# A graph network layer on one core: the pick of the destination parts moved to the head of TensorE's step

## The chip, the cores and the metric

The kernel runs on one core of a Trainium2 chip. The metric is the device time in microseconds (us). TensorE multiplies matrices, VectorE and ScalarE work on rows of 128 partitions, GpSimd issues the gathers (indirect DMAs) here, and SyncE issues the plain loads. The engines run side by side, each through its own instructions in order, and wait for each other by semaphores.

## The reference

Four blocks follow each other on 6250 nodes of 256 numbers; each adds its result to `x`. The change touches the first one alone, an attention over 100000 edges of 8 types, sorted by destination:

```python
h_all = jnp.einsum('nf,rof->rno', x, W).reshape(r, n, h, d)
h_src = h_all[edge_type, src]
h_dst = h_all[edge_type, dst]
scores = jnp.einsum('ehd,hd->eh', h_src, attn_src) + jnp.einsum('ehd,hd->eh', h_dst, attn_dst)
scores = jnp.where(scores > 0, scores, NEG_SLOPE * scores)
amax = jnp.maximum(jax.ops.segment_max(scores, dst, num_segments=n), 0.0)
w = jnp.exp(scores - amax[dst])
w = w / (jax.ops.segment_sum(w, dst, num_segments=n) + 1e-12)
out = jax.ops.segment_sum(h_src * w[..., None], dst, num_segments=n)
```

With 8 heads of 32 numbers, a row of an edge has 256 numbers and 8 score parts. The other blocks are a routed network of 32 experts, a second graph block and one of 8 experts with two per row.

## The kernel before

`relation_rows` computes all rows of the first block and stores them in a table in DRAM (`h_tab`, 264 numbers a row). The stage of this study is the one behind it, `attend0`. It walks over the sorted edges in 110 steps (`STEPS0`). A step has 4 groups of 256 edges (`SG`), that is 8 gathers of 128 rows (`ST`), and a window has 4 steps (`WS0`). A group belongs to one block of 128 destination nodes.

All loops over steps are written out when the program is built, so each engine has one long list of instructions, and the order of the calls below is the order on the engine.

- GpSimd gathers the rows of step n into a ring of 8 steps (L785). For a slot that is in use it waits for `summed`, until TensorE has summed the step 8 before.
- ScalarE makes two one-hot arrays from local row numbers: `hotT` for step n + 2 (`turn`, L820 and L824; for a buffer it waits for `picked`, two steps back) and `hot` for step m + 1 (`one_hot`, L831 and L836). In a turning step it takes the exponentials (L843).
- TensorE in iteration n: `pick(n + 1)` (L1031) multiplies `hotT` with the destination parts of the step's four blocks, 8 matmuls of 64 columns. Which blocks they are it reads from a packed word by a register load (`unpacked`). It waits for `turned` and for `kept_ok` of two steps back. `total(m, j)`, j from 0 to 3, with m = n - 5 (`LAG`), sums the weighted rows of a group (L1042, 2 matmuls of 264 columns). It waits for `hot_ok` and for the messages of its half, `msg_ok`. Each total counts up `summed`.
- VectorE in iteration n: adds totals 2 and 3 of the step before to the nodes (`add`, L904), masks the pick (`keep`, L875) between the two, multiplies rows with weights (`messages`, L897, two halves), reduces (L880), adds totals 0 and 1, and adds the score (`add_src`, L887).
- Each fourth iteration is a turning one: TensorE transposes the scores of the window (`turn_scores`, L1048), VectorE takes maxima forward and backward (L915, L919), TensorE turns the row ends (`turn_ends`, L1053), VectorE links them (L932, L933) and makes carries (L937), TensorE turns these (`turn_carry`, L1059), VectorE goes under the maximum (L953, L955), ScalarE takes the exponential and TensorE turns the weights (`turn_weights`, L1065). Messages of the next step need these weights. The iteration behind a turning one is a fading one: `spread_fade` (L1072) spreads a factor with which VectorE rescales one block.

The record of a matmul in single precision has two entries, so 8 matmuls stand as x16.

Of the kernel before, what the change touches and what calls it, by code (L numbers as in the profile page):

```python
# [30 lines left out]
STEPS0 = -(-GROUPS0 // SG)  # L31
# [100 lines left out]
def col(ap, start, size=1):  # L132

    out = ap[:, start:start + size] if isinstance(start, int) else ap[:, bass.ds(start, size)]
    if size == 1 and len(ap.shape) > 2:
        names = " ".join("abcd"[: len(ap.shape) - 2])
        out = out.rearrange(f"p o {names} -> p (o {names})")
    return out
# [596 lines left out]
def attend0(nc, a, k):  # L735

    with Stage(nc, "sum") as s:
# [39 lines left out]
        @block.gpsimd  # L778
        def _(pool):
            nc.gpsimd.memset(zero[:, :], 0.0).then_inc(zero_ok, 1)  # L780
            for n in range(STEPS0):
                if n >= RING:
                    pool.wait_ge(summed, (n - RING + 1) * SG)
                for t in range(n * ST, (n + 1) * ST):
                    nc.gpsimd.indirect_dma_start(ring[:, t % (RING * ST), :], None, k.h_tab,  # L785
                                                 bass.IndirectOffsetOnAxis(k.edge_row[:, t:t + 1], 0)).then_inc(gathered[n % RING], 16)
# [236 lines left out]
        @block.tensor  # L1023
        def _(pe):
            def pick(n):
                b = unpacked(nc, PE, k.blocks[0:1, n:n + 1], BITS, SG, NT - 1)
                pe.wait_ge(turned, n + 1)
                if n >= 2:
                    pe.wait_ge(kept_ok, n - 1)
                for u in range(ST):  # L1030
                    last = nc.tensor.matmul(pick_b[n % 2][:, u * R * H0:(u + 1) * R * H0], hotT[:, n % 2, u, :], col(k.dst_half, b[u // G]), start=True, stop=True)  # L1031
                last.then_inc(picked, 1)

            def total(m, j):
                g = m * SG + j
                pe.wait_ge(hot_ok, m + 1)
                pe.wait_ge(msg_ok, m * 2 + j // 2 + 1)
                if g >= SG:
                    pe.wait_ge(added, g - SG + 1)
                for u in range(G):  # L1040
                    t = j * G + u
                    last = nc.tensor.matmul(sum_b[j][:, 0:W0], hot[:, m % 2, t, :], ring[:, m % RING * ST + t, :], start=(u == 0), stop=(u == G - 1))  # L1042
                last.then_inc(summed, 1)

            def turn_scores(w):
                pe.wait_ge(scored, min((w + 1) * WS0, STEPS0))
                for j in range(G):
                    last = nc.tensor.transpose(side_b[:, j * P:(j + 1) * P], score[:, w % 2, j, :, :].rearrange("p g h -> p (g h)"), k.ident[:, :])  # L1048
                last.then_inc(score_ps, 1)

            def turn_ends(w):
                pe.wait_ge(seg_ok, w * 2 + 2)
                nc.tensor.transpose(side_b[0:1, 0:P], seg[:, GE - 1:GE], k.ident[:, :])  # L1053
                nc.tensor.transpose(side_b[0:1, P:2 * P], seg[:, 0:1], k.ident[:, :]).then_inc(ends_ps, 1)

            def turn_carry(w):
                pe.wait_ge(carry_ok, w + 1)
                for j in range(2):
                    last = nc.tensor.transpose(side_b[:, 2 * P + j:2 * P + j + 1], carry[:, j, :, :].rearrange("o c h -> o (c h)"), k.ident[0:1, 0:1])  # L1059
                last.then_inc(carry_ps, 1)  # L1060

            def turn_weights(w):
                pe.wait_ge(exp_ok, w + 1)
                for j in range(G):
                    last = nc.tensor.transpose(w_b[:, 0:GE].rearrange("p (g j h) -> p j g h", j=G, h=H0)[:, j], ex[:, j * P:(j + 1) * P], k.ident[:, :])  # L1065
                last.then_inc(w_ps, 1)

            def spread_fade(w, m):

                pe.wait_ge(less_ok, w + 1)  # L1070
                pe.wait_ge(hot_ok, m + 1)
                nc.tensor.matmul(side_b[:, GAIN:GAIN + H0], hot[0:1, m % 2, 0, :], fade[0:1, :], start=True, stop=True).then_inc(gain_ps, 1)  # L1072

            pick(0)
            for n in range(STEPS0 + LAG):
                m, w = n - LAG, n // WS0 - 1
                adding = 0 <= m < STEPS0
                turning, fading = n % WS0 == 0 and 0 <= w < WIN0, n % WS0 == 1 and 0 <= w < WIN0
                if turning:
                    turn_scores(w)  # L1080
                if fading:
                    spread_fade(w, m)
                if turning:
                    turn_ends(w)
                if adding:
                    total(m, 0)
                    total(m, 1)
                if n + 1 < STEPS0:
                    pick(n + 1)
                if turning:  # L1090
                    turn_carry(w)
                if adding:
                    total(m, 2)
                    total(m, 3)
                if turning:
                    turn_weights(w)

def unpacked(nc, eng, ap, bits, n, top):

    word = registers(nc, eng, ap, bits ** n - 1)[0]
    width = bits.bit_length() - 1
    return [((word >> (width * j)) & (bits - 1)).with_bounds(min_val=0, max_val=top) for j in range(n)]
# [1229 lines left out]
```

## Time and profile before

| | |
|---|---|
| time, median of 3 runs | 3355.17 us (3353.14 to 3358.48) |
| time of the profiled execution | 3355.17 us |
| its span, first to last instruction | 3353.4 us |
| mean granted TensorE clock | 0.777 of full |
| busy over the span | PE 70%, DVE 55%, POOL 47%, ACT 41% |
| `attend0` | from about 434 to about 1870 us |

### The profile page before, as it was taken

What the parts mean: (1) busy time and instruction counts of PE and PEld (TensorE: products, weight loads), DVE (VectorE), ACT (ScalarE), POOL (GpSimd) and SP (SyncE); (2) the same over time, 40 slices, a digit from 0 to 9 for tenths busy, and PEclk for the clock granted to TensorE, in tenths of its full rate; (3) what the DMA queues carried; (4) which work ended last, traced back from release to release, by engine and by line L of the source; (5) the groups of instructions that cost most, each with busy time, mean ns of one, the idle gap of its engine ahead of it and who ended that gap; (6) DMA issues with size and microseconds to landing.
All of it is one profiled execution on the core that took longest, in us unless ns stands there. A gap on an engine that the chain in (4) does not pass through costs nothing. (4 is left out here: it accounts for less than half of the span.)

```text
span 3353.4 us, 48415 instructions
## 1 busy us (share of the span) xinstructions
PE 2356.9 (70%) x13240; PEld 1983.9 (59%) x13241; DVE 1831.5 (55%) x4562; ACT 1363.7 (41%) x3021; POOL 1564.9 (47%) x1492
## 2 busy tenths in 40 slices
PE   7999925766667676776667554966123359999998
PEld 6888824555555555555555443744123149999998
DVE  2311025566565556556556775336488866566555
ACT  3444414544444454454444111524044044444444
POOL 0056164666666666666663212544630035555554
PEclk8999956777777777777777655878555579999999
DMA  6456353444444444444455531566341052222232
GB/s 189 142 196 244 162 146 84 122 120 116 115 121 119 113 119 119 111 126 113 114 115 65 154 113 47 148 151 151 73 97 58 15 154 45 46 47 45 47 50 27
DMA packets 188407, 364.18 MB, mean 109 GB/s; under 512 B 44334, under 2 KB 120725, under 8 KB 181582
## 3 DMA queue, kind: packets, MB, share of 16 engines
q0 software_dynamic: 78160, 187.31, 25.3%
q1 hardware_dynamic: 106510, 171.10, 15.6%
q10 hardware_dynamic: 3584, 3.98, 0.4%
q8 instruction: 65, 1.06, 0.1%
q14 instruction: 88, 0.72, 0.1%
HBM read 247.26 MB, written 117.28 MB: 109 GB/s over the span
## 5 line engine op out<-in xcount | busy, mean ns | idle before, releaser
L785 POOL DMA_INDIRECT sum_ring<-h_tab,gnn_edge_row x880 | 838.7, 953 | 533.5 <-PE sum_bank L1042 251.8
L1042 PE MATMUL sum_bank<-sum_ring,sum_one_hot 128*128 128x264 f32 x1760 | 640.9, 527 | 280.5 <-issue 247.4
L1042 PEld LDWEIGHTS sum_bank<-sum_ring,sum_one_hot 128*128 128x128 f32 x1760 | 440.7, 262 | 408.6 <-issue 277.0
L904 DVE TENSOR_TENSOR nodes_acc<-sum_bank,nodes_acc 128x264 f32 x440 | 188.6, 429 | 330.2 <-PE sum_bank L1042 228.4
L699 PE MATMUL rows_bank<-rows_w_rows,rows_xnT 128*128 128x264 f32 x1568 | 360.9, 389 | 4.0 <-ACT rows_h_rows L495 4.0
L1031 PEld LDWEIGHTS sum_bank<-gnn_dst_half,sum_one_hot_T 128*128 128x128 f32 x1760 | 300.4, 256 | 100.2 <-issue 82.0
L1031 PE MATMUL sum_bank<-gnn_dst_half,sum_one_hot_T 128*128 x1760 | 285.6, 333 | 80.8 <-ACT sum_one_hot_T L824 46.4
L699 PEld LDWEIGHTS rows_bank<-rows_w_rows,rows_xnT 128*128 128x128 f32 x1568 | 296.3, 192 | 53.8 <-ACT rows_h_rows L495 4.8
L824 ACT ACTIVATE sum_one_hot_T<-sum_distance,all_ones 128x1024 f32<-128x1024 bf16 x110 | 126.3, 1148 | 474.4 <-DMA rows_attn_blocks<-in_L_gnn_attn_dst_dram 422.7
L2089 POOL DMA_INDIRECT out_dram<-moe_y,slots_nodes x112 | 189.0, 1687 | 265.3 <-ACT moe_y L2112 248.3
L831 ACT ACTIVATE sum_distance_by_lane<-all_iota,gnn_minus_local 128x128 bf16<-128x128 f32 x880 | 267.4, 386 | 0.1
L897 DVE TENSOR_TENSOR sum_ring<-sum_ring,sum_bank 128x1024 f32<-128x1024 f32 x220 | 266.0, 1211 | 0.4 <-ACT sum_ring L845 0.4
L2080 POOL DMA_INDIRECT moe_tile<-normal,slots_rows x116 | 140.7, 1213 | 245.2 <-PEq L70 172.2
L495 ACT ACTIVATE rows_h_rows<-rows_bank 128x264 f32<-128x264 f32 x392 | 152.7, 391 | 202.8 <-PE rows_bank L699 193.2
L2128 ACT ACTIVATE moe_hidden<-moe_bank,moe_b_T 128x256 f32<-128x256 f32 x456 | 186.3, 477 | 40.2 <-PE moe_bank L2238 22.6
L2238 PE MATMUL moe_bank<-moe_x_high,moe_w_high 128*128 128x256 f16 x912 | 175.9, 275 | 1.7 <-DVE moe_x_low L2180 1.7
L2238 PE MATMUL moe_bank<-moe_x_low,moe_w_high 128*128 128x256 f16 x912 | 175.6, 275 | 0.0
L2238 PE MATMUL moe_bank<-moe_x_high,moe_w_low 128*128 128x256 f16 x912 | 175.6, 275 | 0.0
L596 DVE COPY gnn_dst_half<-rows_bank 128x64 f32<-128x64 f32 x49 | 11.0, 225 | 294.8 <-PE rows_bank L704 294.8
L2190 DVE SCALAR_TENSOR_TENSOR moe_hidden_low<-moe_hidden,moe_hidden_high 128x512 f16<-128x512 f32 x228 | 157.8, 692 | 7.8
L2248 PE MATMUL moe_bank<-moe_w_high,moe_hidden_low 128*128 x560 | 152.6, 273 | 0.0
L2248 PE MATMUL moe_bank<-moe_w_high,moe_hidden_high 128*128 x560 | 152.6, 273 | 0.0
(437 smaller groups left out, 4481.6 us busy)
## 6 DMA issues: line engine op xcount, KB each, us to landing
h_tab<-rows_h_rows SPq DMA_DIRECT2D x49, 1056.0 KB, 4.0
sum_local_rows<-local_tab SPq DMA_DIRECT2D x110, 256.0 KB
slots_stage<-in_L_ffn_W_dram SPq DMA_DIRECT2D x16, 1024.0 KB
sum_ring<-h_tab,gnn_edge_row POOLq DMA_INDIRECT x880
mask_tab<-rows_masks POOLq DMA_DIRECT2D x7, 1560.0 KB
sum_masks<-mask_tab SPq DMA_DIRECT2D x28, 390.0 KB
results<-moe_tiles SPq DMA_DIRECT2D x80, 128.0 KB
g_tab<-gnn_rows_out SPq DMA_DIRECT2D x49, 132.0 KB
```

The source lines that it names most:

```text
L699: last = nc.tensor.matmul(bank[2 + r % 4][:, 0:W0], norm.xT[:, u, c * P:(c + 1) * P], wx[:, c, r, :], start=(c == 0), stop=(c == DC - 1))
L785: nc.gpsimd.indirect_dma_start(ring[:, t % (RING * ST), :], None, k.h_tab, bass.IndirectOffsetOnAxis(k.edge_row[:, t:t + 1], 0)).then_inc( ...
L831: last = nc.scalar.activation(off[:, u * P:(u + 1) * P], k.iota[:, :], ACT.Abs, bias=k.minus_local[:, m * ST + u:m * ST + u + 1])
L897: nc.vector.tensor_tensor(to, to, by, ALU.mult).then_inc(msg_ok, 1)
L904: nc.vector.tensor_tensor(col(k.acc, b), sum_b[g % SG][:, 0:W0], col(k.acc, b), ALU.add).then_inc(added, 1)
L1031: last = nc.tensor.matmul(pick_b[n % 2][:, u * R * H0:(u + 1) * R * H0], hotT[:, n % 2, u, :], col(k.dst_half, b[u // G]), start=True, sto ...
L1042: last = nc.tensor.matmul(sum_b[j][:, 0:W0], hot[:, m % 2, t, :], ring[:, m % RING * ST + t, :], start=(u == 0), stop=(u == G - 1))
L2089: nc.gpsimd.indirect_dma_start(a["out"], bass.IndirectOffsetOnAxis(k.slot_node[:, 2 * n + h:2 * n + h + 1], 0), y[:, n % 2, h, :], None, b ...
L2128: last = nc.scalar.activation(hg[:, q, m * B1:(m + 1) * B1], bank[q][:, m * B1:(m + 1) * B1], ACT.Gelu, scale=1.0 / (XS * WS), bias=col(b1 ...
L2190: nc.vector.scalar_tensor_tensor(low, f, HS, high, ALU.mult, ALU.subtract).then_inc(hs_ok.sem, 1)
L2238: last = nc.tensor.matmul(bank[q][:, m * B1:(m + 1) * B1], w1[pw][:, c, bass.ds(e * F1 + (2 * q + m) * P, P)], xh[px][:, u, c, :], start=( ...
L2248: last = nc.tensor.matmul(bank[6 + u][:, h * D:(h + 1) * D], hh[ph][:, u, m, h * P:(h + 1) * P], w2[pw][m][:, bass.ds(e * D, D)], start=(m ...
```

## The change

One call is moved within TensorE's iteration in `attend0`. The call that multiplies out the destination parts for the next step, `pick(n + 1)`, stood behind the first two totals; it now stands ahead of `spread_fade`, `turn_ends` and all totals, behind `turn_scores` alone.

```diff
                 if turning:
                     turn_scores(w)
+                if n + 1 < STEPS0:
+                    pick(n + 1)
                 if fading:
                     spread_fade(w, m)
                 if turning:
                     turn_ends(w)
                 if adding:
                     total(m, 0)
                     total(m, 1)
-                if n + 1 < STEPS0:
-                    pick(n + 1)
                 if turning:
                     turn_carry(w)
                 if adding:
                     total(m, 2)
                     total(m, 3)
                 if turning:
                     turn_weights(w)
```

## Rows read from the trace of the kernel before

**Rows 1.** Timeline, VectorE: first and last of 105 score additions (start, us, instruction).
```profile
535.83 0.23 DVE L887 TENSOR_TENSOR sum_score<-sum_dst_part,sum_ring 128x64 f32<-128x64 f32 x1
...
1819.30 0.23 DVE L887 TENSOR_TENSOR sum_score<-sum_dst_part,sum_ring 128x64 f32<-128x64 f32 x1
```

**Rows 2.** Busy time of each engine over the stage's steady part.
```profile
core 0: us, PE busy (x) PEld busy (x) DVE busy (x) ACT busy (x) POOL busy (x), PEclk, DMA share, GB/s
536.00:1820.00 1284.00, 882.66 (x3584) 717.17 (x3585) 757.00 (x1534) 614.00 (x1220) 777.86 (x816) 0.74 0.45 115
```

**Rows 3.** Groups of instructions in that stretch: the gathers.
```profile
L785 POOL DMA_INDIRECT sum_ring<-h_tab,gnn_edge_row x816 | 777.9, 953 | 513.9 <-PE sum_bank L1042 251.8 <-issue 217.7 <-remote 44.4
```

**Rows 4.** Waits in that stretch: us in total, times, longest.
```profile
ACT sum_one_hot_T L824 <- DMA rows_attn_blocks<-in_L_gnn_attn_dst_dram: 350.6, 60, 8.1
...
POOL sum_ring L785 <- PE sum_bank L1042: 251.8, 80, 32.5
...
POOL sum_ring L785 <- issue: 217.7, 714, 0.3
...
PE sum_bank L1042 <- issue: 239.8, 89, 6.7
...
DVE nodes_acc L904 <- PE sum_bank L1042: 216.8, 95, 6.3
...
POOL sum_ring L785 <- remote: 44.4, 22, 2.1
```

**Rows 5.** Timeline of one plain step, all engines, from its pick on.
```profile
1233.37 1.89 PE L1031 MATMUL sum_bank<-gnn_dst_half,sum_one_hot_T 128*128 x16
...
1235.10 2.00 PE L1042 MATMUL sum_bank<-sum_ring,sum_one_hot 128*128 128x264 f32 x8
...
1235.46 0.95 POOL L785 DMA_INDIRECT sum_ring<-h_tab,gnn_edge_row  x1 [0.30 <-issue]
...
1238.30 1.15 ACT L824 ACTIVATE sum_one_hot_T<-sum_distance,all_ones 128x1024 f32<-128x1024 bf16 x1 [3.44 <-DMA rows_attn_blocks<-in_L_gnn_attn_dst_dram]
...
1238.56 0.43 DVE L904 TENSOR_TENSOR nodes_acc<-sum_bank,nodes_acc 128x264 f32 x1 [4.09 <-PE sum_bank L1042]
...
1238.59 0.94 POOL L785 DMA_INDIRECT sum_ring<-h_tab,gnn_edge_row  x1 [2.18 <-PE sum_bank L1042]
...
1241.15 3.86 PE L1042 MATMUL sum_bank<-sum_ring,sum_one_hot 128*128 128x264 f32 x8 [4.06 <-issue]
```

**Rows 6.** Two stretches of that step; the last shares are PEclk, DMA and GB/s.
```profile
1235.00:1237.00 2.00, 2.00 (x11) 1.48 (x10) 0.00 (x0) 0.00 (x0) 1.11 (x2) 1.00 0.63 134
1241.15:1245.00 3.85, 3.85 (x10) 3.03 (x10) 2.58 (x4) 2.82 (x5) 2.94 (x4) 0.50 0.39 105
```

**Rows 7.** Timeline of the start of the stage, gathers without a pause.
```profile
450.77 3.67 PE L1031 MATMUL sum_bank<-gnn_dst_half,sum_one_hot_T 128*128 x16 [2.11 <-issue]
...
485.19 0.69 DVE L875 TENSOR_TENSOR sum_kept_relation<-sum_bank,sum_relation 128x512 f32<-128x512 f32 x1 [33.19 <-DMA rows_attn_blocks<-in_L_gnn_attn_dst_dram]
...
514.40 0.95 POOL L785 DMA_INDIRECT sum_ring<-h_tab,gnn_edge_row  x1 [0.31 <-issue]
...
523.05 0.69 DVE L875 TENSOR_TENSOR sum_kept_relation<-sum_bank,sum_relation 128x512 f32<-128x512 f32 x1 [35.59 <-DMA rows_attn_blocks<-in_L_gnn_attn_dst_dram]
...
525.42 0.69 DVE L875 TENSOR_TENSOR sum_kept_relation<-sum_bank,sum_relation 128x512 f32<-128x512 f32 x1
```

**Rows 8.** Timeline of one turning step.
```profile
1213.51 0.94 POOL L785 DMA_INDIRECT sum_ring<-h_tab,gnn_edge_row  x1 [3.37 <-PE sum_bank L1042]
...
1216.14 0.37 PE L1053 MATMUL sum_bank<-all_ident,sum_segment_max 128*1 128x128 f32 x1 [2.69 <-DVE sum_segment_max L919]
...
1220.26 0.61 DVE L937 TENSOR_TENSOR sum_carry<-sum_links,sum_gates 1x256 f32<-1x256 f32 x1
...
1221.89 2.33 PE L1031 MATMUL sum_bank<-gnn_dst_half,sum_one_hot_T 128*128 x16
...
1225.05 0.16 DVE L948 COPY sum_carry_col<-sum_bank 128x2 f32<-128x2 f32 x1 [2.33 <-PE sum_bank L1059]
...
1226.68 0.95 POOL L785 DMA_INDIRECT sum_ring<-h_tab,gnn_edge_row  x1 [3.19 <-PE sum_bank L1042]
```

## The prediction

> **What bounds the kernel now.** I read the lines of the page first, to find the stage that the change touches, then one window over that stage, then its waits, then one step row by row. The stage is the edge aggregation of the first layer. Its steady part is 26 windows of four steps, from one score addition to the one 104 steps later, 1819.30 - 535.83 = 1283.5 us [rows 1]: 49.4 us a window, 12.34 us a step. In it no engine is full: TensorE is recorded busy for 883 of 1284 us at a granted clock of 0.74, GpSimd for 778 [rows 2]. A gather takes 0.953 us and 0.30 us of issue follow it (217.7 us in 714 times) [rows 3, 4], so eight gathers take 10.03 us, 40.1 us a window. That is the floor: each step needs eight.
>
> What else a step pays for is in the waits [rows 4]: GpSimd waits 251.8 + 44.4 us for sums of TensorE, VectorE 216.8 us for the same sums, TensorE about 240 us ahead of the sums (for messages), ScalarE 350.6 us ahead of `hotT`. That last wait carries a false name; the code there (L823) waits for `picked`.
>
> One plain step shows the cycle [rows 5]. `pick` is recorded from 1233.37 for 1.89 us, `total` 2 and 3 from 1235.10 for 2.00 us. ScalarE (waiting for the pick), VectorE (for total 2) and GpSimd (for total 3) all go on within 0.3 us, at 1238.30, 1238.56 and 1238.59. So these matmuls counted as done at about 1238.3, not at 1235.3 and 1237.1. Then VectorE adds, masks and multiplies, and TensorE starts the next totals at 1241.15: 2.8 us after the release. Those first totals take 3.86 us at a granted clock of 0.50, 1.2 GHz; the later ones 2.00 us at 1.00, 2.4 GHz [rows 6].
>
> What happened at 1238.3? The batch's last gather began at 1235.46 and ended at 1236.41 [rows 5]. I followed this through the stage: of the 76 outside the turning steps from the tenth `hotT` write on, 64 start 1.68 to 2.00 us after a batch's last gather ended, 10 start 0.3 to 1.1 us after it, 2 in the middle of a batch. The pick's own record lies anywhere from 0.4 to 5.5 us earlier. The start of the stage shows the same, larger [rows 7]: a pick recorded from 450.77 for 3.67 us while gathers run without a pause until 515.35, and VectorE gets picks at 485.19 and 523.05, after 33.2 and 35.6 us of idling; 2.4 us later comes the next. I read it so: a pick that falls among running gathers is held until they are through, and what TensorE has behind it is held too. No semaphore in the code ties them.
>
> The Trainium skill (Perfetto Trace Analysis, Summary: the profiler window per engine type) says that TensorE's recorded end is an estimate and that a gather's record ends with its descriptors, the data moving later. The trace agrees: the waiting engines start 1.2 us after the recorded end of total 3, and 1.9 us after the gather's.
>
> **The change, part by part.** Nothing is added or removed: `pick(n + 1)`, 16 recorded weight loads and matmuls, one register load and four unpacked fields, moves from behind `total` 0 and 1 to the head of TensorE's iteration. It is moved past `spread_fade` (fading step), `turn_ends` (turning step) and two totals. No DMA is issued by it, no queue of SyncE or GpSimd is passed. What it waits for (`turned`, two ahead, and `kept_ok` of the step before) is there by then: ScalarE writes `hotT` two steps ahead, and VectorE masked the step before.
>
> (a) Plain step. The pick now runs in the 2.8 us in which TensorE has nothing [rows 5]. A pick of 1.89 us is hidden whole; one of 3.5 us would stick out 0.7 us. If nothing were held, the loop would be 2.8 + 3.86 + 2.00 = 8.7 us, under the 10.03 us of the gathers.
>
> (b) Plain step with the hold. TensorE's queue runs on: once totals 2 and 3 have their messages, the next pick is issued behind them, among running gathers. It is held, and the two totals ahead of it are not. So they release GpSimd in time (8.7 us is under 10.03) and it goes straight on to another batch; the pick comes out only when that one is through. In the held step, the totals are computed behind the pick and come out with it, and so does the next pick. The cycle is then one free and one held step: two batches and one landing, 20.06 + 1.9 = about 21.9 us, where two steps now take 24.7. Gain 2.8 us a pair.
>
> (c) Turning step. Now 1226.68 - 1213.51 = 13.2 us [rows 8]. `turn_ends`, at 1216.14, is ahead of the pick and comes in time; the pick follows total 1 and delays `turn_carry`, for which VectorE idles 2.33 us before 1225.05. With the pick in front and free, it lies in the 2.69 us that TensorE waits ahead of 1216.14, and up to 2.3 us is gained, 10.9 us: nearly the gathers' 10.03. With the pick held, `turn_ends` comes out behind it, after two batches and the landing (21.9 us after the batch of the step before began), and then the rest of the chain is still to run: from row ends to carries 2.8 us (until 1220.87), messages 1.2, totals 2.0 to 3.3, some 6 to 7 us. The free step before and the turning step take 28.6 us, so 18.6 for the turning step: 5.4 lost.
>
> (d) Fading step: the pick's register load comes before the batch's first packets; I take it as free. VectorE's rescale needs `spread_fade` some 4 us later than TensorE could have it, so a pick ahead of it costs nothing; without that cover it would cost its 1.9 to 3.5 us, 26 times.
>
> The sum over a window: fading and held step 21.9, a plain step 10.0, a turning step 13.2 when its pick gets out in a gap between batches, 18.6 when not: 45.1 to 50.5 us, middle 47.8, against 49.4. Over 26 windows the middle gives -1.6 x 26 = -41 us; the ends -4.3 x 26 = -112 and +1.1 x 26 = +29 us. The last five steps have no gathers and no picks, and stay. I take the middle because either state follows from 0.5 us of TensorE's clock (total 3 at 7.5 to 10.4 us after the release, against a batch's 10.0). The profiled execution lasts 3355.17 us (span 3353.4 and 1.8 around it), which is the median of the three runs. Forecast: 3355 - 41 = 3314 us.
>
> **Rivals.**
> *All hidden, gathers bound.* If the hold isn't the pick's own, (a) and the free (c) hold everywhere: a window takes 40.1 to 42.5 us, -6.9 to -9.3 x 26, 3114 to 3176 us, say 3145. For it: the code has no cause for a hold, and the idle time ahead of the totals is real. Against it: the 64 of 76.
>
> *The held turning step decides; slower.* The place is `turn_ends` behind the pick, the price 5.4 us in each window. It decides once the plain steps don't pair: if total 3 comes after the batch ended, three steps stay at the 11.8 us of a batch with its landing and restart, and the window is 3 x 11.8 + 18.6 = 54.0 us, +4.6 x 26 = +120. Between that and 50.5: 3384 to 3475 us, say 3410. The turning steps turn the sign as soon as the pairs give back less than 5.4 us a window.
>
> The Trainium skill (TensorE: Matmul & The Clock Gate, The mechanism) has matmuls strictly first in, first out, in their ends too. The trace agrees: the pick and totals 2 and 3 are released within 0.3 us [rows 5]. That rule speaks against the change, for it puts `turn_ends` and all four totals behind a late pick.
>
> *No effect.* The pick comes out with the batch wherever it stands, and all steps keep their 11.8 to 13.2 us: 3355. For it: the release moves with the gathers, not with the pick.
>
> **How the numbers follow.** Pairs with mixed turning steps, 3314 (own range 3243 to 3345): 0.40. All hidden: 0.22. Slower by turning steps: 0.26. No effect: 0.12. A measurement of this kernel can tell 0.2%, 6.7 us, from no change. Faster: 0.40 + 0.22, less 0.02 that falls near zero, 0.60; same 0.12; slower 0.28. For 8 in 10 the range must take in the whole of the second case's middle and half of the third: 3125 to 3420.
>
> **What would show it.** If the steps are right, the profile after has picks recorded right behind total 3; GpSimd's wait for sums (296 us) falls, with batches in pairs without a pause; VectorE's wait before L904 (216.8 us) becomes one long wait every other step; and TensorE's L1053 in the turning step is followed by a wait of VectorE before L925 of up to 15 us. All hidden would show as GpSimd waiting under 50 us and score additions 10.0 us apart. I am wrong if picks come out in time once issued early, or if gathers stay single with every turning step at 18 us.

## The result, and the profile after

The change made the kernel slower: 3453.3 us median of 4 runs (3441.5 to 3468.7) against 3356.8 (3353.1 to 3365.3), ratio 1.0286, 95% interval 1.0236 to 1.0337. The forecast was 3314 us. The profiled execution took 3437.1 us (span 3435.3).

All of it is lost in `attend0`. The first and the last of the 105 score additions (timeline, VectorE):

```profile
533.02 0.23 DVE L887 TENSOR_TENSOR sum_score<-sum_dst_part,sum_ring 128x64 f32<-128x64 f32 x1
...
1906.59 0.21 DVE L887 TENSOR_TENSOR sum_score<-sum_dst_part,sum_ring 128x64 f32<-128x64 f32 x1
```

They lie 1373.6 us apart, 52.8 us a window, against 1283.5 and 49.4 [rows 1]: 90 us more. Busy times over this stretch and the waits in it (total, times, longest), with the group of the gathers:

```profile
core 0: us, PE busy (x) PEld busy (x) DVE busy (x) ACT busy (x) POOL busy (x), PEclk, DMA share, GB/s
533.00:1915.00 1382.00, 849.77 (x3602) 689.02 (x3603) 769.12 (x1550) 620.37 (x1239) 777.34 (x816) 0.74 0.44 107
```
```profile
ACT sum_fade L841 <- DVE sum_drop L944: 371.3, 23, 19.3
POOL sum_ring L785 <- PE sum_bank L1042: 282.4, 33, 33.5
...
POOL sum_ring L785 <- issue: 224.6, 736, 0.6
...
DVE sum_ends L925 <- DMA rows_window<-dst_line,rows_position_i: 144.9, 20, 8.8
...
POOL sum_ring L785 <- remote: 99.5, 47, 3.6
```
```profile
L785 POOL DMA_INDIRECT sum_ring<-h_tab,gnn_edge_row x816 | 777.3, 953 | 606.5 <-PE sum_bank L1042 282.4 <-issue 224.6 <-remote 99.5
```

No engine works more, and the clock is the same 0.74 [rows 2]. GpSimd's wait for sums rose from 296 us [rows 4] to 282.4 + 99.5 = 381.9: 86 of the 90 us. A new wait is VectorE's ahead of L925, where it takes the row ends that `turn_ends` turned (the name of a DMA is a false one again).

A plain step of after, from its pick on:

```profile
1394.80 1.89 PE L1031 MATMUL sum_bank<-gnn_dst_half,sum_one_hot_T 128*128 x16
...
1396.65 0.43 DVE L904 TENSOR_TENSOR nodes_acc<-sum_bank,nodes_acc 128x264 f32 x1 [2.33 <-PE sum_bank L1042]
1396.68 0.94 POOL L785 DMA_INDIRECT sum_ring<-h_tab,gnn_edge_row  x1 [2.11 <-PE sum_bank L1042]
...
1399.24 5.49 PE L1042 MATMUL sum_bank<-sum_ring,sum_one_hot 128*128 128x264 f32 x16 [2.55 <-issue]
...
1405.45 0.95 POOL L785 DMA_INDIRECT sum_ring<-h_tab,gnn_edge_row  x1 [0.30 <-issue]
...
1408.36 0.95 POOL L785 DMA_INDIRECT sum_ring<-h_tab,gnn_edge_row  x1 [1.96 <-remote]
1408.38 0.43 DVE L904 TENSOR_TENSOR nodes_acc<-sum_bank,nodes_acc 128x264 f32 x1 [3.33 <-remote]
```

The pick is hidden, as forecast. All four totals are recorded done at 1404.73, 8.05 us into a batch that ends at 1406.40. Yet GpSimd goes on only at 1408.36: this step still takes 11.7 us. The turning step behind it:

```profile
1415.37 0.38 PE L1048 MATMUL sum_bank<-all_ident,sum_score 128*128 128x128 f32 x2
...
1415.59 1.90 PE L1031 MATMUL sum_bank<-gnn_dst_half,sum_one_hot_T 128*128 x16
...
1418.38 0.94 POOL L785 DMA_INDIRECT sum_ring<-h_tab,gnn_edge_row  x1 [0.30 <-issue]
...
1422.58 0.37 PE L1053 MATMUL sum_bank<-all_ident,sum_segment_max 128*1 128x128 f32 x1 [5.09 <-DVE nodes_acc L904]
...
1427.34 0.95 POOL L785 DMA_INDIRECT sum_ring<-h_tab,gnn_edge_row  x1 [0.30 <-issue]
1431.28 0.16 DVE L925 COPY sum_ends<-sum_links 1x8 f32<-1x8 f32 x1 [6.71 <-DMA rows_window<-dst_line,rows_position_i]
...
1439.38 0.95 POOL L785 DMA_INDIRECT sum_ring<-h_tab,gnn_edge_row  x1 [11.09 <-PE sum_bank L1042]
```

Here one batch joins the next: GpSimd issues without a pause from 1408.36 to 1428.29, a train of 20 us. The pick, recorded until 1417.5, and the row ends behind it, recorded at 1422.6, reach VectorE only at 1431.28, 3.0 us after the train. Then the rest of the chain runs, and GpSimd starts again 21.0 us after 1418.38; in before the turning step took 13.2 [rows 8].

The windows (four score additions) come in two kinds: 19 of 26 take 53 to 54.6 us, the others 44.9 to 51.8. In before none takes 53 or more.

### The profile page after: what moved, and what is told of

It reads as the page before. It is cut to its first block and busy times, and to the rows that moved or that the text cites. A ratio compares the mean times of both kernels' runs of the same rounds, so it can differ in the third digit from the quotient of the medians.

```text
span 3435.3 us, 48415 instructions
## 1 busy us (share of the span) xinstructions
PE 2315.7 (67%) x13240; PEld 1952.7 (57%) x13241; DVE 1834.0 (53%) x4562; ACT 1364.4 (40%) x3021; POOL 1565.4 (46%) x1492
## 5 line engine op out<-in xcount | busy, mean ns | idle before, releaser
L785 POOL DMA_INDIRECT sum_ring<-h_tab,gnn_edge_row x880 | 838.1, 952 | 626.1 <-PE sum_bank L1042 282.4
L1042 PE MATMUL sum_bank<-sum_ring,sum_one_hot 128*128 128x264 f32 x1760 | 618.1, 520 | 275.0 <-issue 190.0
L1031 PE MATMUL sum_bank<-gnn_dst_half,sum_one_hot_T 128*128 x1760 | 246.3, 301 | 81.9 <-ACT sum_one_hot_T L824 47.4
L1031 PEld LDWEIGHTS sum_bank<-gnn_dst_half,sum_one_hot_T 128*128 128x128 f32 x1760 | 246.9, 221 | 89.1 <-issue 85.6
L836 ACT ACTIVATE sum_one_hot<-sum_distance_by_lane,all_ones 128x1024 f32<-128x1024 bf16 x110 | 126.3, 1148 | 235.7 <-remote 171.3
L2128 ACT ACTIVATE moe_hidden<-moe_bank,moe_b_T 128x256 f32<-128x256 f32 x456 | 186.4, 477 | 40.1 <-PE moe_bank L2238 22.7
```

Of the source, the lines that this page charges most:

```text
L2128: last = nc.scalar.activation(hg[:, q, m * B1:(m + 1) * B1], bank[q][:, m * B1:(m + 1) * B1], ACT.Gelu, scale=1.0 / (XS * WS), bias=col(b1 ...
```

## The experiments

Counts in this section are taken over the 26 windows of `attend0`, from the batches' first gathers and the score additions. "Joined" is a batch that starts less than 10.2 us after the one before. A train is a run of gathers in which GpSimd does not stop for a semaphore. With j counting windows, batches 4j and 4j+1 joined make a train that is over when the turning step's work begins; 4j+1 and 4j+2 joined make one that lies over the turning step. For 4j+3 of `pace_one`, joins are counted by the pause between the two batches (under 0.6 us), as in 15 of its 23 trains the first batch itself takes a little longer. Ratios are to before, with their 95% intervals.

| kernel | us | ratio | us a window | windows of 53 or more | joined at 4j+1 / 4j+2 |
|---|---|---|---|---|---|
| before | 3357 | 1 | 49.4 | 0 | 0 / 0 |
| after | 3453 | 1.029 (1.024 to 1.034) | 52.8 | 19 | 1 / 20 |
| split | 3327 | 0.992 (0.989 to 0.994) | 48.2 | 0 | 3 / 19 |
| turn_only | 3314 | 0.988 (0.984 to 0.991) | 47.7 | 0 | 0 / 0 |
| const_before | 3355 | 0.999 (0.997 to 1.001) | 49.8 | 0 | 1 / 0 |
| once_before | 3352 | 0.999 (0.997 to 1.000) | 49.6 | 0 | 0 / 0 |
| const_after | 3330 | 0.992 (0.989 to 0.995) | 48.7 | 3 | 12 / 4 |
| load_after | 3323 | 0.990 (0.986 to 0.994) | 48.8 | 4 | 14 / 4 |
| once_after | 3324 | 0.991 (0.989 to 0.994) | 48.3 | 2 | 21 / 2 |
| quiet_after | 3436 | 1.025 (1.021 to 1.028) | 52.7 | 16 | 1 / 19 |
| paced_after | 3401 | 1.015 (1.012 to 1.019) | 51.3 | 3 | 0 / 0 |
| paced_turn | 3413 | 1.018 (1.014 to 1.022) | 51.0 | 2 | 0 / 0 |
| pace_one | 3314 | 0.986 (0.984 to 0.989) | 47.8 | 1 | 1 / 0, and 23 at 4j+3 |
| pace_other | 3353 | 0.999 (0.997 to 1.000) | 49.2 | 1 | 23 / 1 |
| half_before | 3167 | 0.945 (0.941 to 0.949) | 43.1 | 0 | batches of 5 us |
| half_after | 2921 | 0.872 (0.868 to 0.875) | 32.9 | 0 | batches of 5 us |
| narrow_before | 3376 | 1.006 (1.004 to 1.008) | 49.5 | 0 | 0 / 0 |
| narrow_after | 3427 | 1.020 (1.017 to 1.024) | 51.2 | 7 | 1 / 12 |

### The change in two halves

`split`: the pick at the head in all but the turning steps. `turn_only`: at the head in the turning steps alone.

```diff
                 if turning:
                     turn_scores(w)
-                if n + 1 < STEPS0:
+                if n + 1 < STEPS0 and not turning:    # turn_only: and turning
                     pick(n + 1)
...
                     total(m, 1)
+                if n + 1 < STEPS0 and turning:        # turn_only: and not turning
+                    pick(n + 1)
                 if turning:
                     turn_carry(w)
```

> The change everywhere but in the 28 turning steps, where the pick stays behind the second sum as in before. Theory 'the turning step decides' (the pick at the head of a turning step is held, and with it the turning of the ends and the four sums): the turning step falls back from about 21 to 23 us to about 13 to 15, a window to 46 to 50 us, and the time to 3300 to 3370. Rival 'the loss is in the plain steps': 3430 or more.

> The change in the 28 turning steps alone (the pick at their head); in all other steps the order of before. With the change in all steps the time was 3453, with it everywhere but in the turning steps 3327. Theory 'the turning step carries the loss': slower than before by 60 us or more, about 3420 to 3480, with turning steps of about 20 us or more between two score additions. Rival 'both halves are needed' (the loss comes of how the plain steps' order and the turning step's order meet): within 30 us of before, 3325 to 3385.

Measured 3327 and 3314 us: each half alone makes the kernel faster, by 0.8% and 1.2%, and only both together lose. `split` came out as its theory said; for `turn_only` the theory fell (60 us or more slower) and its rival held, though on the faster side. The traces tell why. `split` has the same train over the turning step, in 19 windows:

```profile
1240.65 0.94 POOL L785 DMA_INDIRECT sum_ring<-h_tab,gnn_edge_row  x1 [2.09 <-PE sum_bank L1042]
...
1251.94 0.37 PE L1053 MATMUL sum_bank<-all_ident,sum_segment_max 128*1 128x128 f32 x1 [5.24 <-DVE sum_segment_max L919]
...
1253.84 0.36 DVE L925 COPY sum_ends<-sum_links 1x8 f32<-1x8 f32 x1
...
1257.68 2.65 PE L1031 MATMUL sum_bank<-gnn_dst_half,sum_one_hot_T 128*128 x16
...
1259.59 0.95 POOL L785 DMA_INDIRECT sum_ring<-h_tab,gnn_edge_row  x1 [0.30 <-issue]
...
1263.70 0.16 DVE L948 COPY sum_carry_col<-sum_bank 128x2 f32<-128x2 f32 x1 [5.19 <-remote]
1264.06 1.16 POOL L785 DMA_INDIRECT sum_ring<-h_tab,gnn_edge_row  x1 [3.53 <-PE sum_bank L1042]
```

There the row ends stand ahead of the pick. VectorE has them at 1253.84, in the middle of the train, the whole chain up to the carry runs inside it, and only the carry comes at its end; GpSimd goes on 13.4 us after it began its second batch. In after the row ends stand behind a pick that is late, and 8.1 us of chain start only at the train's end. `turn_only` has the pick ahead of the row ends, but no train: its batches stand 11.7 to 13 us apart. How often VectorE idles ahead of L925, from 560 to 1700 us, in after and in `const_after` (below); in `split` and in `turn_only` the list is empty:

```profile
  DMA rows_window<-dst_line,rows_position_i: 131.4, 18
```
```profile
  DMA rows_window<-dst_line,rows_position_i: 34.0, 4
```

### The register load of the pick

I took the register load for what makes the pick late. Two ways without it in both orders, then one that was meant to keep it and drop what comes of it, and one that moves it:

```diff
-                b = unpacked(nc, PE, k.blocks[0:1, n:n + 1], BITS, SG, NT - 1)
+                b = [n * NT // STEPS0] * SG                 # const_before, const_after
...
+                b = same                                    # once_before, once_after: loaded once, ahead of the loop
...
+                registers(nc, PE, k.blocks[0:1, n:n + 1], BITS ** SG - 1)   # load_after
+                b = [n * NT // STEPS0] * SG
...
+                if n % WS0 == 0:                            # quiet_after, end of the turning step
+                    words_in(n + 2, min(n + 2 + WS0, STEPS0))
```

> The order of before; the pick multiplies the block with a number fixed in the program, so that TensorE loads no register for it (which destination block the pick reads is thereby not the reference's; all counts and sizes of operations are). Theory 'the load holds': what TensorE issues behind a register load that falls among running gathers is held until they have landed; without the load nothing is held, the steps go at the gathers' pace of about 10.0 us, a window at 40 to 45 us against 49.4, and the time falls by 100 to 260 us, to 3100 to 3260. Rival 'the gathers hold TensorE whatever it does' (a shared path to memory): the pick is still recorded 1.7 to 2.0 us after a batch's last gather and the time stays within 10 us of 3355. Rival 'narrow matmuls': the same, no change.

> The order of before; one register word is loaded before the loop and every pick takes its block numbers from it (every pick multiplies the blocks of step 0; otherwise nothing is changed). The matmuls' addresses still come from a register, but no load falls among the gathers. Theory 'the load holds': as fast as with fixed numbers, within 20 us of it. Rival 'an address from a register holds': as before, 3345 to 3365, with the pick recorded 1.7 to 2.0 us behind the batch's last gather.

> The order of after (the pick ahead of the sums), again with block numbers fixed in the program and no register load for the pick (the same part of the computation is changed). Theory 'the load holds': the loss of 2.9% against before vanishes wholly, the time lies within 30 us of that of before's order with fixed numbers (3100 to 3260). Rival 'the order itself costs' (the turning step's chain is longer with the pick at its head, whatever it loads): slower than the other order with fixed numbers by 60 us or more. Rival 'gathers hold TensorE whatever it does': as slow as after, about 3450.

> The order of after; each pick still loads its register word, but the matmuls use fixed block numbers (which destination block a pick reads is not the reference's). With load and register addresses this order took 3453, with neither 3330. Theory 'the load makes the difference' (it delays the work behind it, or what is issued behind it is held): as slow as after, 3430 to 3475, windows of 54 us. Rival 'the addresses worked out in registers make it': as fast as without both, 3315 to 3345, windows of 48 us.

> The order of after; one word is loaded ahead of the loop and all picks take their block numbers from it (they multiply the blocks of step 0; the addresses still come from registers, with the shifts and masks). Theory 'the load makes the difference': as fast as with fixed numbers, 3315 to 3345, windows of 48 us. Rival 'the addresses worked out in registers make it': as slow as after, 3430 to 3475.

> The order of after with the reference's blocks; four words are loaded together at the end of each turning step, in place of one ahead of every pick, and the picks shift and mask them. Theory 'the load ahead of the pick makes the difference': 3315 to 3350, faster than before by about 1%, windows of 48 us. Rival 'addresses in registers' or 'a load anywhere in the window': 3430 or more. Between the two if the four loads, some 1.2 us at the end of the turning step, put the step behind it late.

In the order of before nothing changed: 3355 and 3352 us. So neither the load nor the address from a register makes the pick late, and the theory fell. In the order of after, three of four gained, and `quiet_after`, which loads nothing ahead of a pick, lost. `load_after` is no test of the load: its trace has no load of that word on TensorE at all, where after has 110 and `quiet_after` 28, so the unused load was not in the program that ran, and it repeats `const_after`. What does go with the loss is the arithmetic on the word, 11 register operations ahead of each pick (about 1.1 us on TensorE's sequencer in after):

```profile
L291 PEldq TENSOR_LOAD <-gnn_blocks x110: 295/301/485, 431.8 to 1890.8; - x110
```
```profile
L1031 PEldq ALU_OP  x770: 32/36/42, 438.1 to 1892.3; - x193
L1031 PEldq FUSED_REGOPS  x440: 46/46/46, 438.2 to 1892.4; - x147
```

`quiet_after` has the same 770 and 440; `const_after` and `load_after` have none, `once_after` works its addresses out once, ahead of the loop. Read with this difference the four agree; read as tests of the load, as they were planned, `once_after` spoke for it and `quiet_after` against it. The three kernels that gain also read other blocks than the reference's, and no run separates the two. The arithmetic does not cost by itself: in the order of before it makes no difference, and `split`, `turn_only` and `pace_one` (below) have it and gain.

In the traces they differ by the last two columns of the table: where the joined train of a window lies. In `const_after` 12 trains end before the turning step, 4 lie over it, and the other windows have none (most windows take 46.5 to 49.0 us); its 3 windows of 53 and more are among those in which the train lay over it, in the longest of them with the score additions 8.6, 11.8, 11.2, 22.8 us apart, as in after. How the arithmetic moves the train is not shown. Little may be enough: in the step of after shown above, total 3, which decides whether the next batch joins, is recorded done 1.7 us ahead of the batch's end, on the verge of being announced within it.

`const_after` also shows best what "late" is:

```profile
1238.10 1.89 PE L1031 MATMUL sum_bank<-gnn_dst_half,sum_one_hot_T 128*128 128x64 f32 x16
...
1240.27 4.13 PE L1042 MATMUL sum_bank<-sum_ring,sum_one_hot 128*128 128x264 f32 x16 [0.28 <-issue]
...
1248.99 0.94 POOL L785 DMA_INDIRECT sum_ring<-h_tab,gnn_edge_row  x1 [0.30 <-issue]
1253.09 1.15 ACT L824 ACTIVATE sum_one_hot_T<-sum_distance,all_ones 128x1024 f32<-128x1024 bf16 x1 [12.55 <-DMA rows_attn_blocks<-in_L_gnn_attn_dst_dram]
1253.27 0.43 DVE L904 TENSOR_TENSOR nodes_acc<-sum_bank,nodes_acc 128x264 f32 x1 [10.99 <-remote]
1253.50 0.94 POOL L785 DMA_INDIRECT sum_ring<-h_tab,gnn_edge_row  x1 [3.57 <-remote]
```

ScalarE waits for the pick, VectorE for the first total, GpSimd for the fourth. The three go on within 0.41 us of each other. Four totals take TensorE 4.13 us even at 2.4 GHz, so they were not computed then; they were done near 1244.4 and announced 9 us later. The trace's semaphore events say the same: the pick's at 1253.01, the totals' at 1253.07, 1253.13, 1253.19 and 1253.24. Announcements towards TensorE are not held: its totals start within 0.3 us of VectorE's messages in the same train. The Trainium skill (Perfetto Trace Analysis, Summary: the profiler window per engine type) has the spreading of a semaphore outside TensorE's record; the trace agrees, for these 9 to 13 us are in no record of TensorE.

### What holds the announcements

Half of the gathers (the ring cleared once in place of the rest, the sums miss half of the edges), and all gathers with rows of 32 bytes:

```diff
-                for t in range(n * ST, (n + 1) * ST):
+                for t in range(n * ST, (n + 1) * ST, 2):                      # half
...
-                    nc.gpsimd.indirect_dma_start(ring[:, t % (RING * ST), :], None, k.h_tab,
+                    nc.gpsimd.indirect_dma_start(ring[:, t % (RING * ST), 0:8], None,      # narrow
+                                                 k.h_tab.rearrange("n (a b) -> (n a) b", b=8),
```

> The order of before with every second gather left out (4 of 8 per step; the ring is cleared once in their place, so the sums miss half of the edges); a batch lasts 4.9 us. Theory 'gathers under way hold TensorE's announcements': short trains hold little, the step goes by VectorE's and TensorE's own work, a window of 38 to 44 us, 3050 to 3230 in all. Rival 'the holds have nothing to do with gathers': picks are still announced late by 1 to 4 us, the time stays over 3300.

> The order of after with every second gather left out in the same way. Theory 'trains': the loss against the other order is gone, within 25 us of it on either side. Rival 'the pick at the head of the turning step costs by itself': slower than the other order with half of the gathers by 60 us or more.

> The order of after with all gathers, but each row gathered is 32 bytes wide in place of 1056 (the ring is cleared once; what is gathered is not the reference's). GpSimd's work and the number of packets are as before, the traffic is 1/33. Theory 'GpSimd's issuing holds the announcements': trains of 10 and 20 us stay, and late announcements with them, released some 1 to 2 us behind the last gather; the time stays over 3300. Theory 'the gathers' traffic holds them': announcements come at once, windows near the 40 us that GpSimd's issuing needs, 3080 to 3200.

> The order of before with rows of 32 bytes, as the one with the other order. Theory 'GpSimd's issuing holds them': picks announced 1 to 2 us behind a batch's last gather as with full rows, within 40 us of 3355. Theory 'traffic': 3080 to 3200.

"Late" is counted here on the `hotT` writes, from the eleventh on, for which ScalarE stood idle: does the write start over 0.5 us behind the recorded end of its pick? In before 74 of 75 do, in `half_before` 0 of 73. That does not show that short trains hold nothing, for in `half_before` every pick behind the start of the stage was recorded done in a pause of GpSimd. In `half_after` 17 picks were recorded done about 3 us into a batch of 4.7 us; all came out 0.8 to 2.6 us late, at most 1 us behind the batch. So a short train holds as well, but it is soon over. The order of after was not level but far ahead: 2921 us against 3167, a miss of the expected 25 us either way. Its steps (score additions 8.6 and 6.1 us apart) and its turning step, in which VectorE has the row ends 1.9 us after L1055 began:

```profile
852.00 0.22 DVE L889 TENSOR_TENSOR sum_score<-sum_dst_part,sum_ring 128x64 f32<-128x64 f32 x1
...
860.62 0.21 DVE L889 TENSOR_TENSOR sum_score<-sum_dst_part,sum_ring 128x64 f32<-128x64 f32 x1
...
866.74 0.22 DVE L889 TENSOR_TENSOR sum_score<-sum_dst_part,sum_ring 128x64 f32<-128x64 f32 x1
...
872.88 0.22 DVE L889 TENSOR_TENSOR sum_score<-sum_dst_part,sum_ring 128x64 f32<-128x64 f32 x1
...
877.66 0.27 PE L1055 MATMUL sum_bank<-all_ident,sum_segment_max 128*1 128x128 f32 x1 [0.96 <-issue]
...
879.57 0.37 DVE L927 COPY sum_ends<-sum_links 1x8 f32<-1x8 f32 x1
```

So the order itself is the better one, by 10 us a window, once the trains are 5 us long.

With rows of 32 bytes the picture stayed: in the order of before 74 of 75 such writes started over 0.5 us behind their pick, and the order of after has its trains, its late row ends and about half of its loss, 51 us (3427 against 3376; both start their steady part 21 to 27 us later, for the clearing). Its train lay over the turning step in 12 windows, against 20. The stage moved 31 GB/s in place of 107 to 115 [rows 2]. One turning step of `narrow_after`:

```profile
1108.39 1.90 PE L1033 MATMUL sum_bank<-gnn_dst_half,sum_one_hot_T 128*128 x16
...
1116.09 0.37 PE L1055 MATMUL sum_bank<-all_ident,sum_segment_max 128*1 128x128 f32 x1 [5.80 <-DVE sum_segment_max L917]
...
1119.99 0.94 POOL L786 DMA_INDIRECT sum_ring<-h_tab,gnn_edge_row  x1 [0.30 <-issue]
1124.10 0.16 DVE L927 COPY sum_ends<-sum_links 1x8 f32<-1x8 f32 x1 [6.01 <-DMA rows_window<-dst_line,rows_position_i]
```

So late announcements go with GpSimd's gathers, but not with the bytes they move. Issuing is not separated from the number of packets, which fell only from 48 to 32 a gather on GpSimd's queue (and did not stay as it was, as I had expected).

### Waits that move the train

`paced_after` and `paced_turn` let GpSimd wait for the batch before at every batch, `pace_one` and `pace_other` at every fourth:

```diff
                     pool.wait_ge(summed, (n - RING + 1) * SG)
+                if n >= RING and n % WS0 == 2:        # pace_one; pace_other: == 0; paced_*: every n
+                    pool.wait_ge(gathered[(n - 1) % RING], ((n - 1) // RING + 1) * ST * 16)
```

> The change as it is, and GpSimd also waits, ahead of each batch of gathers, until the batch before has landed (about 1.7 us more per batch that would have followed at once; no batch can join another to a train of 20 us). Theory 'a long train of gathers holds TensorE's announcements': no train is longer than 10 us, the turning step falls from 21 to 13 to 15 us, a window from 54.5 to 47 to 50 us, and the time from 3453 to 3310 to 3370 us, although GpSimd waits more. Rival 'the pick at the head of the turning step costs by itself': the wait only adds, 3450 to 3600.

> The change in the turning steps alone, with the same wait of GpSimd for the batch before. Without the wait this version took 3314 and its batches stood 11.7 to 13.0 us apart, so that none joined another. Theory 'trains': the wait finds almost nothing to hold back, 3305 to 3330. Rival 'GpSimd's wait costs by itself': slower by 1.7 us for each of about 100 batches, 3400 or more.

> The change as it is, and GpSimd waits for the batch before to land ahead of every fourth batch alone, number 4j+2, which in the slow windows of after started at once behind 4j+1 and made the train of 20 us that lay over the turning step. Theory 'the joined train over the turning step is the whole loss': windows of 47.5 to 49.5 us everywhere, 3315 to 3350, about 110 us less than after with 27 waits added. Rival 'the pick at the head of the turning step costs by itself' or 'any added wait only adds': 3440 or more.

> A control: the same number of waits, ahead of batches 4j, which in after never follow the batch before at once (they stand 11.8 us behind it). Theory 'the joined train over the turning step': the train stays where it is, windows of 54.5 us, 3430 to 3480. Rival 'any wait that breaks the rhythm helps': as fast as the other version with waits, under 3380.

`pace_one` is the strongest evidence. 25 waits more on GpSimd, ahead of the batch that would join over the turning step, and the time fell from 3453 to 3314 us; 1 window of 26 takes 53 us or more. But it did not do so by removing the train. A batch 4j+2 that waits, and what follows:

```profile
1051.07 0.94 POOL L787 DMA_INDIRECT sum_ring<-h_tab,gnn_edge_row  x1 [2.56 <-DMA sum_ring<-h_tab,gnn_edge_row]
1052.06 0.15 DVE L927 COPY sum_ends<-sum_links 1x8 f32<-1x8 f32 x1
...
1059.52 1.99 PE L1033 MATMUL sum_bank<-gnn_dst_half,sum_one_hot_T 128*128 x16
...
1061.20 0.95 POOL L787 DMA_INDIRECT sum_ring<-h_tab,gnn_edge_row  x1 [0.30 <-issue]
...
1070.88 0.26 PE L1033 MATMUL sum_bank<-gnn_dst_half,sum_one_hot_T 128*128 x1 [2.61 <-issue]
1072.99 0.27 PE L1033 MATMUL sum_bank<-gnn_dst_half,sum_one_hot_T 128*128 x1 [1.85 <-issue]
...
1074.36 0.94 POOL L787 DMA_INDIRECT sum_ring<-h_tab,gnn_edge_row  x1 [3.46 <-remote]
```

The row ends are announced at 1050.75, before the batch begins, and the rest of the turning chain gets through in its first 8.5 us. So batch 4j+3 starts at once behind it, at 1061.20, and a train of 20 us stands here too, in 23 windows. It lies over the fading step: the pick recorded until 1061.5 is announced at 1073.82. Three kernels thus have a train in 20 to 23 of their windows: over the turning step 3453 us, ending ahead of it (`pace_other`) 3353, beginning with it (`pace_one`) 3314, as fast as `turn_only`, which has none. The place of the train decides. The held pick also shows that more than announcements can be held: the eight matmuls of the next pick have no wait between them, yet some stand 2 to 3 us apart here. Such gaps, of over 1 us inside a pick, occur in 23 picks of `pace_one` and in none of after; what causes them is not shown.

Waits at every batch did remove the trains of 20 us, but each batch then costs 12.2 us or more in place of 11.8 (landing, not announcements, sets the pace), so 52 us came back rather than the 80 to 140 expected, and on top of `turn_only`, which had no such train, they cost 3%: there the rival held that the wait costs by itself. The control `pace_other` missed its expectation: I expected 3430 or more, it took 3353. Its waits do not leave the train where it was. Batch 4j now starts up to 2 us later than in after, the sums that batch 4j+1 needs are announced by its end, and the join moves there (23 windows, against 1 in after), ahead of the turning step. Its windows take 49.2 us, as in before. That supports the place of the train as the cause, but it is no control for "any wait helps"; `paced_turn`, where waits only cost, is a better one.

`turn_only` (with the reference's blocks, no added wait) and `pace_one` both beat before, by 1.2% and 1.4%. In `turn_only` the 47.7 us of a window are four single batches, 11.7 to 11.9 us apart in most windows: the 10 us of a batch and the pause until the last announcement is out. In `pace_one` a window has about the same length by another road, with batches 13.0, 11.8, 12.3 and 10.8 us apart (medians).

## Why the prediction was wrong

**What bounds the kernel.** Right: floor of 40.1 us of gathers a window, and the rest is GpSimd's wait for sums that are recorded done. That announcements come 1.7 to 2.0 us after a batch's last gather was read from the rows, and it held for single batches in the other kernels; behind a train of 20 us it is about 3 us. I put it down to the pick: a pick that falls among running gathers is held. It is not about the pick. Totals and row ends are held alike, and picks early in a train are not: in after 21 of the 36 picks recorded done in the first 5 us of a train were announced within 0.5 us, and 1 of the 43 later ones.

**(a) The pick is hidden in TensorE's wait.** Right: TensorE has its pick done before the next totals, and with half of the gathers a plain step takes 6.1 us.

**(b) Plain steps pair.** This step failed, in the sentence that the two totals ahead of the pick are not held, "so they release GpSimd in time". They were computed in time, total 3 at 8.05 us of 10.0, under the 8.7 forecast. But they are held as a pick is: total 3 came out only behind the batch, and GpSimd went on at 1408.36 [1.96 <-remote]. So two of the three other steps kept their 11.7 to 11.8 us, and only one pair a window formed, at the worst place, ahead of the turning step's chain.

**(c) The turning step.** Right in kind: the row ends came out behind the held pick, after two batches. Sizes: free step and turning step took 31.0 us against 28.6, since a train of 20 us lets announcements out 3.0 us after its last gather and not 1.9, and the chain from the row ends to the next batch is 8.1 us, not 6 to 7. The Trainium skill (TensorE: Matmul & The Clock Gate, The mechanism) has matmuls strictly in order; the trace agrees: pick, row ends and two totals were announced at 1431.21, 1431.26, 1431.32 and 1431.38. In `split`, with the row ends ahead of the pick, the turning step under the same kind of train took 13.4 us in place of 21.0.

**(d) The fading step.** Not tested by itself; nothing spoke against it.

**The sum.** The rival "the held turning step decides" had a window at 3 x 11.8 + 18.6 = 54.0 us. Most windows took 54.4 to 54.6, but as 11.8 + 11.7 + 10.0 + 21.0: one step was shorter and the turning step longer than in the rival, so that the sizes agree so closely is luck. 19 of 26 windows took over 53 us; the others stayed under, which makes +90 us in place of +120, inside its 3384 to 3475. It had 0.26, the pairs 0.40: I let 0.5 us of TensorE's clock decide between them, where what counts is when announcements come out. The middle between turning steps of 13.2 and 18.6 us was not met either: most took 21.0. "What would show it" was half met: picks stood behind total 3, L925 waited up to 8.8 us; GpSimd's wait did not fall but rose by 86 us. Of the signs of being wrong one showed in part: at least 27 of 106 picks came out within 0.5 us.

**What stays open.** How gathers hold TensorE's announcements back, whether by GpSimd's issuing or by their packets, and what starts a hold. The place in the train matters: in before at least 55 of the 63 totals recorded done 2.5 to 5 us into a batch were announced within 0.5 us, at least 18 of 105 in the next 2.5 us, 12 of 91 after that ("at least", as some announcements are missing from the trace). But some come out later in a train, and in `half_after` some were held at 3 us. Why the train settles on one place or the other, and what the register arithmetic has to do with it, was not tried.

## What to carry to other kernels

Where an engine waits for a semaphore of TensorE while GpSimd issues gathers, ask when the announcement comes out, not when the matmul ends: here mostly only in GpSimd's next pause, so the length and place of a train of gathers is a cost of its own, and a wait added to GpSimd can make the kernel faster. Put the work of a serial chain ahead of work that only has to be ready later, and time the halves of a reordering alone: two that each gained about 1% lost 2.9% together.

## What I had not expected of the hardware

Matmuls done at 1240.0 to 1244.4 us were announced at 1253.01 to 1253.24, one every 0.06 us, 3.1 us after GpSimd's last gather, while messages of other engines to TensorE came through within 0.3 us. How late goes with how long GpSimd goes on issuing: 0.8 to 2.6 us for 17 picks of `half_after` with batches of 4.7 us, 13 us in a train of 20 us. It does not go with the bytes: with 31 GB/s in place of 115, 74 of 75 waits for a pick were still over 0.5 us. Late in the trains of `pace_one` some of TensorE's own matmuls stood 2 to 3 us apart.
